# Router logits in four partition quarters and a 96-row rounded bias product in the first expert layer

## The chip, the cores and the metric

One core of a Trainium2 chip runs the whole program. The metric is the device time of one execution in microseconds (us), and the median of a few executions is compared. A change within 0.2% (3.8 us) counts as no change here.

## What is computed

The reference is a stack over 8 sequences of 512 tokens with 128 features. The part that matters here is the first expert layer, which runs twice, once before and once after a Mamba layer:

```python
gate = jnp.einsum('bsd,de->bse', x, W_gate)                # 8 experts
kth = jax.lax.top_k(gate, K)[0][..., -1:]                  # K = 2
mask = jax.nn.softmax(jnp.where(gate >= kth, gate, -jnp.inf), axis=-1)
h = jax.nn.relu(jnp.einsum('bsd,edh->bseh', x, W1) + b1)
y = jnp.einsum('bseh,ehd->bsed', h, W2) + b2
return (y * mask[..., None]).mean(axis=-2)
```

Here x is the layer norm of the stream. Every expert is computed for every token, and the mask weights the results. The bias b2 enters as the product mask · b2.

## The kernel before

`front` builds the first stage: the two runs of the expert layer (`ffn0`, called A with tiles tagged "a" and F with tiles tagged "b") and the Mamba layer M between them. The three are woven by hand. Each engine has a generator for each of A, M and F, and `weave` steps them slot by slot: A runs ahead, M begins 56 slots later, F begins at slot 110. `pace` says how many steps of A fall in a slot: 1 at first, 1 or 2 while M runs with it, 4 in 5 slots once F runs too. Every engine executes its own list strictly in that order, and waits on semaphores where it needs another engine.

One step of `ffn0` on TensorE (`pe`, lines 332 to 377) is a chunk of 128 hidden units of one expert, for 512 tokens: three rounded products (`three`, lines 123 to 125) into one of two banks, and, for the chunk of two steps before, four full-precision products of 128x128 (line 359) into an output bank. A sequence has 8 experts of 4 chunks, so 32 steps. ScalarE takes each bank through Relu (line 390); VectorE adds a finished expert's output, weighted by the mask, to the stream (line 418).

Beside these steps lie a few small ones for each sequence, at fixed places in the 32 steps. `prep_pe`, `prep_act`, `prep_dve` and `prep_pool` prepare the next sequence; the tuples `PREP_PE`, `PREP_ACT`, `PREP_DVE` and `PREP_POOL` (lines 248 and 249) say at which step each piece stands. Statistics and norm come first. TensorE then turns the normalised tokens (T, line 114). ScalarE copies the result and its rounded part (lines 283 and 287), and VectorE makes the rest (line 302, called lo). TensorE makes the router logits (line 268): for each block of 128 tokens the turned tokens are the weights of the array and the gate matrix, 8 columns, streams through. VectorE copies the logits (line 305) and makes the mask mk (lines 310 to 330) with one Exp on ScalarE (line 290).

The bias product belongs to the sequence itself. At step 2 TensorE turns the mask, 128x32, into 32 rows (line 367); ScalarE copies it (mkT, line 395); at step 6 TensorE multiplies its 32 rows (4 token blocks of 8 experts) by a block-diagonal tile of b2 in full precision (line 374), and VectorE adds the product to the stream (line 423).

All of T, logits, turned mask and bias product, of A and of F, go through one PSUM bank, number 6, called XB. `XB.free` holds the event that frees it from its last use in program order, and each new use waits for that event on TensorE. F's uses therefore wait for A's and the other way round.

At the start SyncE issues the loads: the tokens, the gate matrix, b1, four copies of b2 (line 202), then the experts' weights. GpSimd splits these into a rounded part and a rest (lines 216 and 218) before TensorE may use them.

Of the kernel before, what the change touches and what calls it, by code (L numbers as in the profile page):

```python
# [184 lines left out]
def ffn0_up(nc, S, sb, w, cleared):  # L185

    W = dict(up_hi=sb("up_hi", [P, E, HID], F32R), up_lo=sb("up_lo", [P, E, HID], F32R), dn=sb("dn", [P, E, HC, D]), wg=sb("wg", [P, E]),
             b1=sb("b1", [P, E, HC]), b1_rows=sb("b1_rows", [E * HC, P]), b2=sb("b2", [NT * E, NT * D]))
    W["small"], W["b2_ld"], W["b2_zero"] = S.dma("f0_small_loaded", 1, ("wg", "b1")), S.dma("f0_b2_loaded", NT), cleared
# [23 lines left out]
    def pool(eng):  # L213
        for e in range(E):
# [8 lines left out]
def ffn0(S, C, sb, W, tag, x_at, x_ready, acc_at, acc_ready, hbank, ybank, HB, YB, XB, late=0):  # L223
# [8 lines left out]
    lg, top = sb("lg" + tag, [P, NT, E]), sb("top" + tag, [P, NT, 8])  # L232
    sel, ex, den = sb("sel" + tag, [P, NT, E]), sb("ex" + tag, [P, NT, E]), sb("den" + tag, [P, NT])
    mk = [sb(f"mk{p}" + tag, [P, NT, E]) for p in range(2)]
    mkT = sb("mkT" + tag, [NT * E, P])
# [20 lines left out]
    def prep_pe(eng, s):  # L256
# [7 lines left out]
        if s == 0:  # L264
            eng.wait_ge(W["small"].sem, W["small"].at(0, "b1"))
        XB.wait(eng)
        for k in range(NT):
            x = eng.matmul(XB.psum[:, k * E:(k + 1) * E], xT[:, k * P:(k + 1) * P], W["wg"][:], start=True, stop=True)
        x.then_inc(pp.sem)
        XB.free = (pd.sem, pd.at(s, "lg"))  # L270
        yield

    def prep_act(eng, s):
# [14 lines left out]
        yield  # L288
        eng.wait_ge(pd.sem, pd.at(s, "sub"))
# [3 lines left out]
    def prep_dve(eng, s):  # L293
# [10 lines left out]
        eng.wait_ge(pp.sem, pp.at(s, "gate"))  # L304
        eng.tensor_copy(lg[:], XB.psum[:, 0:NT * E].rearrange("p (k e) -> p k e", e=E)).then_inc(pd.sem)
# [24 lines left out]
        eng.scalar_tensor_tensor(mk[q][:], ex[:], 0.5 / E, den[:, :, None].to_broadcast([P, NT, E]), ALU.mult, ALU.mult).then_inc(pd.sem)  # L330
        yield

    def pe(eng):
        side = Side(eng, prep_pe, PREP_PE)
        for v in SLOTS:
# [28 lines left out]
            if 0 <= s < NSEQ and j == 2:  # L364
                eng.wait_ge(pd.sem, pd.at(s, "mk"))
                XB.wait(eng)
                eng.transpose(XB.psum[0:NT * E, 0:P], mk[s % 2][:].rearrange("p k e -> p (k e)"), C["ident"][:]).then_inc(bias_p.sem)
                XB.free = (bias_a.sem, bias_a.at(s))
            if 0 <= s < NSEQ and j == HC + LEAD:
                if s == 0:  # L370
                    eng.wait_ge(W["b2_ld"].sem, W["b2_ld"].at(NT - 1))
# [3 lines left out]
                XB.free = (bias_d.sem, bias_d.at(s))  # L375
# [3 lines left out]
    def act(eng):  # L379
        side = Side(eng, prep_act, PREP_ACT)  # L380
        for v in SLOTS:
            s, j = divmod(v, NJ)
            if 0 <= v < END:
# [7 lines left out]
                if j == 2:  # L391
# [3 lines left out]
                    eng.copy(mkT[:], XB.psum[0:NT * E, 0:P]).then_inc(bias_a.sem)  # L395
# [3 lines left out]
    def dve(eng):  # L399
        side = Side(eng, prep_dve, PREP_DVE)  # L400
        for v in SLOTS:
            J = v - LEAD - late
            s, j = divmod(J, NJ)
            if 0 <= J < END:
                e, c = divmod(j, HC)
                q = s % 2
                if c == HC - 1:
# [4 lines left out]
                    elif e == 1:  # L412
                        eng.wait_ge(bias_d.sem, bias_d.at(s))
# [1840 lines left out]
```

## Time and profile before

| | us |
|---|---|
| median of three runs | 1887.43 |
| the runs | 1886.67 to 1887.50 |
| the profiled execution | 1886.88 |
| its span in the trace | 1885.1 |
| first stage, about | 0 to 1100 |

PE is TensorE's matmul row, PEld its weight loads, DVE is VectorE, ACT ScalarE, POOL GpSimd, SP SyncE. "PEclk" is the granted TensorE clock as a share of 2.4 GHz; the other level of it is 0.5. In a timeline row the first number is the start and the second the time until the last of the merged instructions ends, which for matmuls includes the pipeline's latency; the distance from start to start tells what a step costs. A full-precision product shows as two records, a rounded one as one.

### The profile page before, as it was taken

How to read it: one execution, taken by the hardware profiler on the slowest of the kernel's cores; microseconds unless marked ns; L12 is line 12 of the kernel's file. 1: busy time of each engine (PE TensorE's matmuls, PEld its weight loads, DVE VectorE, ACT ScalarE, POOL GpSimd, SP SyncE). 2: the span in 40 equal slices, each digit the busy share in tenths (PEclk: the TensorE clock that was granted, in tenths of full speed). 3: DMA queues.
4: the chain of work that ended last, by engine and by line, in shares of the span. 5: the costliest groups of instructions: out<-in, count | busy, mean ns of one | idle time of the engine just before them, and what ended most of it. 6: DMA issues, size and time to landing. Idle time of an engine off the chain costs nothing. (4 is left out here: it accounts for less than half of the span.)

```text
span 1885.1 us, 35637 instructions
## 1 busy us (share of the span) xinstructions
PE 1736.4 (92%) x12089; PEld 1507.4 (80%) x12089; DVE 1255.5 (67%) x2932; ACT 1101.3 (58%) x1937; POOL 1208.4 (64%) x1199
## 2 busy tenths in 40 slices
PE   7999898898989989988788999999899999999998
PEld 6888777787877777876567887888799999987887
DVE  2358889777797877879887437444477766656443
ACT  3476766666656766666665554343577777653442
POOL 3238787776777867779897716465556555544663
PEclk9999999999999999999889999999899999999999
DMA  5023333332223233332231501112454435201113
GB/s 148 1 75 116 101 105 94 98 97 90 97 83 112 94 104 93 93 99 85 84 95 42 151 7 50 36 48 62 137 179 140 123 114 155 68 21 39 47 50 103
DMA packets 121358, 166.71 MB, mean 88 GB/s; under 512 B 14646, under 2 KB 56604, under 8 KB 121180
## 3 DMA queue, kind: packets, MB, share of 16 engines
q1 hardware_dynamic: 114140, 148.82, 25.9%
q0 software_dynamic: 7040, 15.60, 2.6%
q8 instruction: 101, 1.65, 0.4%
q14 instruction: 77, 0.63, 0.1%
HBM read 114.17 MB, written 50.20 MB: 87 GB/s over the span
## 5 line engine op out<-in xcount | busy, mean ns | idle before, releaser
L808 POOL TENSOR_TENSOR db<-du_m,bt 128x512 f32<-128x512 f32 x256 | 328.4, 1284 | 140.9 <-DVE bank L813 140.4
L813 DVE TENSOR_TENSOR_SCAN bank<-bank,db 128x512 f32<-128x512 f32 x256 | 312.5, 1221 | 11.4 <-ACT bank L798 11.2
L839 POOL TENSOR_TENSOR y_m<-y_m,ph 128x512 f32<-128x512 f32 x240 | 313.4, 1306 | 0.3 <-DVE ph L828 0.3
L798 ACT ACTIVATE bank<-dt_m,a_neg 128x512 f32<-128x512 f32 x256 | 176.1, 688 | 84.9 <-DVE ph L828 78.9
L828 DVE TENSOR_TENSOR ph<-bank,ct 128x512 f32<-128x512 f32 x240 | 165.9, 691 | 8.6 <-POOL y_m L839 0.5
L1329 POOL TENSOR_TENSOR s_a<-s_a,mx_a 128x768 f32<-128x768 f32 x64 | 94.2, 1472 | 87.1 <-DVE mx_a L1412 87.1
L1443 PE MATMUL bank<-vb_a,pT_a 96*128 96x64 f32 x1024 | 121.6, 272 | 0.0
L1443 PEld LDWEIGHTS bank<-vb_a,pT_a 96*128 96x128 f32 x1024 | 119.6, 192 | 0.1
L359 PEld LDWEIGHTS bank<-dn,hf1b 128*128 128x128 f32 x680 | 91.2, 196 | 17.5 <-DVE x_all L418 7.8
L359 PEld LDWEIGHTS bank<-dn,hf2b 128*128 128x128 f32 x680 | 91.3, 196 | 16.4 <-DVE x_all L418 6.6
L359 PE MATMUL bank<-dn,hf1b 128*128 128x128 f32 x680 | 92.8, 281 | 7.9 <-DVE x_all L418 6.0
L359 PEld LDWEIGHTS bank<-dn,hf0b 128*128 128x128 f32 x688 | 90.6, 193 | 11.2 <-DVE x_all L418 2.7
L359 PE MATMUL bank<-dn,hf2b 128*128 128x128 f32 x680 | 92.7, 280 | 7.0 <-DVE x_all L418 4.9
L359 PEld LDWEIGHTS bank<-dn,hf1a 128*128 128x128 f32 x680 | 91.7, 196 | 8.1 <-DVE x_all L418 0.4
L359 PEld LDWEIGHTS bank<-dn,hf2a 128*128 128x128 f32 x680 | 90.7, 194 | 7.6
L359 PEld LDWEIGHTS bank<-dn,hf0a 128*128 128x128 f32 x688 | 90.0, 191 | 7.5 <-DVE x_all L418 0.2
L359 PE MATMUL bank<-dn,hf0b 128*128 128x128 f32 x688 | 92.0, 277 | 2.0 <-DVE x_all L418 1.5
L359 PE MATMUL bank<-dn,hf1a 128*128 128x128 f32 x680 | 92.1, 280 | 0.0
L359 PE MATMUL bank<-dn,hf2a 128*128 128x128 f32 x680 | 91.1, 278 | 0.0
L390 ACT ACTIVATE hf0a<-bank,b 128x512 f32<-128x512 f32 x86 | 58.9, 685 | 55.0 <-PE bank L125 54.5
L359 PE MATMUL bank<-dn,hf0a 128*128 128x128 f32 x688 | 90.6, 275 | 0.0
L390 ACT ACTIVATE hf1a<-bank,b 128x512 f32<-128x512 f32 x85 | 58.2, 685 | 53.2 <-PE bank L125 53.1
(469 smaller groups left out, 4872.9 us busy)
## 6 DMA issues: line engine op xcount, KB each, us to landing
bt<-bc_rows SPq DMA_DIRECT2D x128, 256.0 KB, 3.5
ct<-bc_rows SPq DMA_DIRECT2D x128, 256.0 KB, 3.4
sorted<-zero_row SPq DMA_DIRECT2D x64, 288.0 KB, 4.0
k_strips_a<-k_rows SPq DMA_DIRECT2D x32, 256.0 KB, 3.1
q_strips_a<-q_rows SPq DMA_DIRECT2D x32, 256.0 KB, 3.8
q_rows<-q_hi_a SPq DMA_DIRECT2D x16, 256.0 KB, 3.0
q_rows<-q_lo_a SPq DMA_DIRECT2D x16, 256.0 KB, 3.2
k_rows<-k_hi_a SPq DMA_DIRECT2D x16, 256.0 KB, 3.3
```

The lines of the kernel that those rows point to most:

```text
L359: x = eng.matmul(Y.psum[:, t], hf[r][:, t], W["dn"][:, e, c, :], start=c == 0 and k == 0, stop=c == HC - 1 and k == NT - 1, skip_group_che ...
L390: eng.activation(hf[v % NR][:], HB[hbank(v)].psum[:], ACT.Relu, bias=W["b1"][:, e, c:c + 1]).then_inc(relu.sem)
L798: eng.activation(DH[J % 2][:], dt[s % 2][:, j % NH, :], ACT.Exp, scale=a_neg[:, j % NH, j // NH:j // NH + 1]).then_inc(da_done.sem)
L808: eng.tensor_tensor(db[J % RD][:], du[s % 2][:, j % NH, :], bt[N % RB][:], ALU.mult).then_inc(db_done.sem)
L813: eng.tensor_tensor_scan(DH[J % 2][:], DH[J % 2][:], db[J % RD][:], 0.0, ALU.mult, ALU.add).then_inc(hs_done.sem)
L828: eng.tensor_tensor(out, DH[J % 2][:], ct[N % RB][:], ALU.mult).then_inc(ph_done.sem)
L839: eng.tensor_tensor(y[s % 2][:, j % NH, :], y[s % 2][:, j % NH, :], ph[J % RP][:], ALU.add).then_inc(ys_done.sem)
L1329: eng.tensor_tensor(X[:], X[:], M[:, :, None].to_broadcast([P, UB, KW]), ALU.subtract).then_inc(sub_done.sem)
L1443: x = eng.matmul(BO[:, at:at + 2 * GD], pT[u % 2][:, c * BB + j, :], vb[s % 2][:, b:NB + 1:NB - b, g * GD:(g + 1) * GD], start=True, stop= ...
```

## The change

- **Router.** The gate matrix, padded with zeros to 32 columns, becomes the weights of the array, and each token block streams through, 128 columns; block k writes its logits as rows to partitions 32k to 32k+31 of XB. ScalarE copies the 128x128 result (gT), TensorE turns it back in one transpose ("turned"), and VectorE copies the 32 useful columns out with a stride.
- **Bias.** The mask is written three times side by side, so that its transpose has 96 rows. ScalarE's copy of it rounds; VectorE replaces rows 32 to 63 by the rest of the rounding. The tile of b2 has 96 rows too: rounded, rounded, rest. One rounded product of 96 rows takes the place of the full-precision one of 32.
- **Places.** The pieces of the preparation up to the logits stand one step earlier, the pieces from the logits' copy to the mask two steps later.
- **Start.** Twelve loads of b2 instead of four, into a tile of F that is not yet in use; two GpSimd instructions make the rounded tile before the experts' weights are split; the gate matrix is loaded after a clearing, behind b1.

```diff
 def sync_small(eng):
-        eng.dma_start(W["wg"][:], w["gate"]).then_inc(W["small"].sem, 16)
         eng.dma_start(W["b1_rows"][:], w["b1"]).then_inc(W["small"].sem, 16)
-        eng.wait_ge(W["b2_zero"].sem, W["b2_zero"].at(0, "b2"))
-        for k in range(NT):
-            eng.dma_start(W["b2"][k * E:(k + 1) * E, k * D:(k + 1) * D], w["b2"]).then_inc(W["b2_ld"].sem, 16)
+        eng.wait_ge(W["b2_zero"].sem, W["b2_zero"].at(0, "zero"))
+        eng.dma_start(W["wg"][:, 0:E], w["gate"]).then_inc(W["wg_ld"].sem, 16)
+        for k in range(3 * NT):
+            eng.dma_start(W["b2_raw"][k * E:(k + 1) * E, k % NT * D:(k % NT + 1) * D], w["b2"]).then_inc(W["b2_ld"].sem, 16)
...
     def pool(eng):
+        eng.wait_ge(W["b2_ld"].sem, W["b2_ld"].at(3 * NT - 1))
+        eng.tensor_copy(W["b2"][:], W["b2_raw"][0:3 * NT * E, :]).then_inc(W["b2_zero"].sem)
+        eng.wait_ge(W["b2_zero"].sem, W["b2_zero"].at(0, "hi"))
+        eng.tensor_tensor(W["b2"][2 * NT * E:, :], W["b2_raw"][2 * NT * E:3 * NT * E, :], W["b2"][2 * NT * E:, :].bitcast(F32), ALU.subtract).then_inc(W["b2_zero"].sem)
...
-    PREP_PE, PREP_ACT, PREP_POOL = (25, 27), (24, 25, 25, 28), (23,)
-    PREP_DVE = (22, 22, 25, 27, 27, 27, 27, 29, 29, 29, 29)
+    PREP_PE, PREP_ACT, PREP_POOL = (24, 26, 28), (23, 24, 24, 26, 30), (22,)
+    PREP_DVE = (21, 21, 24, 29, 29, 29, 29, 31, 31, 31, 31)
...
         for k in range(NT):
-            x = eng.matmul(XB.psum[:, k * E:(k + 1) * E], xT[:, k * P:(k + 1) * P], W["wg"][:], start=True, stop=True)
+            x = eng.matmul(XB.psum[k * QB:(k + 1) * QB, 0:P], W["wg"][:], xT[:, k * P:(k + 1) * P], start=True, stop=True)
         x.then_inc(pp.sem)
+        XB.free = (pa.sem, pa.at(s, "gT"))
+        yield
+        XB.wait(eng)
+        eng.transpose(XB.psum[:, 0:P], gT[:], C["ident"][:]).then_inc(pp.sem)
         XB.free = (pd.sem, pd.at(s, "lg"))
...
+        eng.wait_ge(pp.sem, pp.at(s, "gate"))
+        eng.copy(gT[:], XB.psum[:, 0:P]).then_inc(pa.sem)
...
-        eng.scalar_tensor_tensor(mk[q][:], ex[:], 0.5 / E, den[:, :, None].to_broadcast([P, NT, E]), ALU.mult, ALU.mult).then_inc(pd.sem)
+        for part in range(3):
+            x = eng.scalar_tensor_tensor(mk[q][:, part, :, :], ex[:], 0.5 / E, den[:, :, None].to_broadcast([P, NT, E]), ALU.mult, ALU.mult)
+        x.then_inc(pd.sem)
...
-                eng.transpose(XB.psum[0:NT * E, 0:P], mk[s % 2][:].rearrange("p k e -> p (k e)"), C["ident"][:]).then_inc(bias_p.sem)
-                XB.free = (bias_a.sem, bias_a.at(s))
+                eng.transpose(XB.psum[0:3 * NT * E, 0:P], mk[s % 2][:].rearrange("p r k e -> p (r k e)"), C["ident"][:]).then_inc(bias_p.sem)
+                XB.free = (bias_d.sem, bias_d.at(s, "lo"))
...
-                eng.wait_ge(bias_a.sem, bias_a.at(s))
+                eng.wait_ge(bias_d.sem, bias_d.at(s, "lo"))
                 XB.wait(eng)
                 eng.matmul(XB.psum[:], mkT[:], W["b2"][:], start=True, stop=True).then_inc(bias_p.sem)
...
+                if j == 0:
+                    eng.wait_ge(bias_a.sem, bias_a.at(s))
+                    eng.tensor_tensor(mkT[NT * E:2 * NT * E, :], XB.psum[NT * E:2 * NT * E, 0:P], mkT[NT * E:2 * NT * E, :].bitcast(F32), ALU.subtract).then_inc(bias_d.sem)
```

The order of TensorE at the start of the program, before (b_rows is b1, xna the normalised tokens of A's first sequence, up_hi and up_lo the experts' first weights):

```order
L1035 MATMUL bank<-ident,b_rows 128x32
L114 MATMUL bank<-ident,xna 128x128 x4
L268 MATMUL bank<-wg,xTa 128x8 x4
L123 MATMUL bank<-xT_hi0a,up_hi 128x512
L124 MATMUL bank<-xT_lo0a,up_hi 128x512
```

And now:

```order
L1055 MATMUL bank<-ident,b_rows 128x32
L114 MATMUL bank<-ident,xna 128x128 x4
L273 MATMUL bank<-xTa,wg 32x128 x4
L278 MATMUL bank<-ident,gTa 128x128
L123 MATMUL bank<-xT_hi0a,up_hi 128x512
L124 MATMUL bank<-xT_lo0a,up_hi 128x512
```

The turning back of the logits stands in front of the first product of the experts, which cannot start before it.

TensorE where A's sixth preparation meets F's first bias product, before (dn and hf are the second weights and the Relu's results; mkTb is F's turned mask):

```order
L123 MATMUL bank<-xT_hi0b,up_hi 128x512
L124 MATMUL bank<-xT_lo0b,up_hi 128x512
L125 MATMUL bank<-xT_hi0b,up_lo 128x512
L359 MATMUL bank<-dn,hf1b 128x128 x4
L374 MATMUL bank<-b,mkTb 128x512
L123 MATMUL bank<-xT_hi0a,up_hi 128x512
L124 MATMUL bank<-xT_lo0a,up_hi 128x512
L125 MATMUL bank<-xT_hi0a,up_lo 128x512
L359 MATMUL bank<-dn,hf1a 128x128 x4
L114 MATMUL bank<-ident,xna 128x128 x4
```

And now:

```order
L375 MATMUL bank<-dn,hf0a 128x128 x4
L114 MATMUL bank<-ident,xna 128x128 x4
L123 MATMUL bank<-xT_hi0b,up_hi 128x512
L124 MATMUL bank<-xT_lo0b,up_hi 128x512
L125 MATMUL bank<-xT_hi0b,up_lo 128x512
L375 MATMUL bank<-dn,hf1b 128x128 x4
L390 MATMUL bank<-b,mkTb 128x512
L123 MATMUL bank<-xT_hi0a,up_hi 128x512
```

A's T came after F's bias product and now comes one step of F ahead of it. Both use XB, so the bias product now waits until A's turned tokens have been read (lo).

## Rows read from the trace of the kernel before

**Rows 1.** Busy us (instructions) of PE, PEld, DVE, ACT, POOL, then clock, in four stretches.
```profile
25.00:125.00 100.00, 96.08 (x618) 83.83 (x617) 34.02 (x115) 53.29 (x90) 18.29 (x33) 0.98 0.12 36
125.00:825.00 700.00, 645.77 (x3980) 545.17 (x3979) 573.37 (x1118) 464.51 (x771) 529.54 (x466) 0.98 0.32 99
825.00:1015.00 190.00, 150.84 (x830) 122.69 (x830) 168.35 (x281) 114.08 (x185) 173.08 (x147) 0.90 0.29 87
1015.00:1100.00 85.00, 83.62 (x550) 73.24 (x548) 38.65 (x151) 44.15 (x71) 46.70 (x50) 1.00 0.28 84
```
**Rows 2.** Timeline of PE, 195 to 201 us: a wait, and four records after it.
```profile
196.75 3.46 PE L634 MATMUL bank<-u_m,w_x 128*128 128x512 f32 x4 [2.81 <-DVE u_m L730]
```
**Rows 3.** The longest wait of DVE in 25 to 1040 us.
```profile
DVE x_all L418 <- PE bank L359: 136.7, 64, 8.8
```
**Rows 4.** Line 374 (bias product) alone in 125 to 825 and 825 to 1015, PE, PEld.
```profile
125.00:825.00 700.00, 11.41 (x20) 3.13 (x20) 0.98 0.32 99
825.00:1015.00 190.00, 3.36 (x6) 0.88 (x6) 0.90 0.29 87
```
**Rows 5.** Timeline of PE, 24.3 to 28.5 us: steps of A without and with a bias product.
```profile
24.41 1.05 PE L359 MATMUL bank<-dn,hf0a 128*128 128x128 f32 x8
...
25.53 0.40 PE L124 MATMUL bank<-xT_lo0a,up_hi 128*128 128x512 f32 x1
...
26.00 1.05 PE L359 MATMUL bank<-dn,hf1a 128*128 128x128 f32 x8
...
28.37 0.40 PE L124 MATMUL bank<-xT_lo0a,up_hi 128*128 128x512 f32 x1
```
**Rows 6.** Timeline of PE, 203.9 to 205.5 us: around a rounded product of 96 rows.
```profile
203.93 1.05 PE L359 MATMUL bank<-dn,hf2a 128*128 128x128 f32 x8
...
205.30 0.40 PE L124 MATMUL bank<-xT_lo1a,up_hi 128*128 128x512 f32 x1
```
**Rows 7.** Timeline of PE, 183.7 to 188.4 us: the logits between two steps of A.
```profile
186.13 1.05 PE L359 MATMUL bank<-dn,hf2a 128*128 128x128 f32 x8
187.02 0.96 PE L268 MATMUL bank<-wg,xTa 128*128 128x8 f32 x8
187.83 0.48 PE L123 MATMUL bank<-xT_hi0a,up_hi 128*128 128x512 f32 x1
```
**Rows 8.** Timeline of PE, 1405.3 to 1406.2 us: a later stage's products with 32-column weights.
```profile
1405.08 0.39 PE L1443 MATMUL bank<-vb_a,pT_a 96*128 96x64 f32 x2
1405.39 0.69 PE L1465 MATMUL bank<-fold_a,o_a 128*32 128x32 f32 x16
1406.01 0.43 PE L1398 MATMUL bank<-kT_a,qd_a 128*128 128x96 f32 x2
```
**Rows 9.** By line and form, DVE: one writing of the mask.
```profile
L330 DVE SCALAR_TENSOR_TENSOR mk1b<-exb,denb 128x32 f32<-128x32 f32 x4 | 0.8, 192 | 0.1
```
**Rows 10.** Timeline of ACT, 20 to 21.3 us: the copy of the turned mask.
```profile
20.74 0.26 ACT L395 COPY mkTa<-bank 32x128 f32<-32x128 f32 x1 [0.31 <-PE bank L367]
```
**Rows 11.** Line 305 (the logits' copy): its engine's idle time before it, in total and times.
```profile
PE bank L268: 16.4, 8
```
**Rows 12.** Timeline of PE, 536 to 540.5 us: A's transpose of the mask waits for F.
```profile
538.64 0.27 PE L367 MATMUL bank<-ident,mk0a 128*32 128x128 f32 x1 [2.42 <-DVE xT_lo0b L302]
```
**Rows 13.** Timeline of SP, 2 to 5.2 us: the issue of b2.
```profile
3.70 1.37 SPq L202 DMA_DIRECT2D b<-in_L_ffn_b  x4
```
**Rows 14.** Timeline of POOL, 0 to 60 us: the first expert's weights split.
```profile
9.49 0.61 POOL L216 CAST up_hi<-xTb 128x512 fp32r<-128x512 f32 x1
10.19 1.27 POOL L218 TENSOR_TENSOR up_lo<-xTb,up_hi 128x512 fp32r<-128x512 f32 x1
```
**Rows 15.** Timeline of PE, 11 to 19 us: the first logits and the first product.
```profile
14.38 1.85 PE L268 MATMUL bank<-wg,xTa 128*128 128x8 f32 x8 [1.98 <-DVE xT_lo0a L302]
16.08 0.77 PE L123 MATMUL bank<-xT_hi0a,up_hi 128*128 128x512 f32 x1
```
**Rows 16.** Timeline of DVE, 186.5 to 192.5 us: the copy of the logits of rows 7.
```profile
192.17 0.18 DVE L305 COPY lga<-bank 128x32 f32<-128x32 f32 x1
```

More of the change, by code:

```diff
@@ L231, in ffn0 @@
     xT_lo = [sb(f"xT_lo{p}" + tag, [P, SEQ], F32R) for p in range(2)]
-    lg, top = sb("lg" + tag, [P, NT, E]), sb("top" + tag, [P, NT, 8])
+    gT, lg, top = sb("gT" + tag, [P, P]), sb("lg" + tag, [P, NT, E]), sb("top" + tag, [P, NT, 8])
     sel, ex, den = sb("sel" + tag, [P, NT, E]), sb("ex" + tag, [P, NT, E]), sb("den" + tag, [P, NT])
-    mk = [sb(f"mk{p}" + tag, [P, NT, E]) for p in range(2)]
-    mkT = sb("mkT" + tag, [NT * E, P])
+    mk = [sb(f"mk{p}" + tag, [P, 3, NT, E]) for p in range(2)]
+    mkT = sb("mkT" + tag, [3 * NT * E, P], F32R)
     hf = [sb(f"hf{r}" + tag, [P, SEQ]) for r in range(NR)]
@@ L239, in ffn0 @@
     pd = S.count(n + "_prep_dve", NSEQ, ("stats", "mv", "lo", "lg", "top", "sel", "sub", "pick", "sum", "rec", "mk"))
-    pa = S.count(n + "_prep_act", NSEQ, ("out", "xT", "hi", "exp"))
+    pa = S.count(n + "_prep_act", NSEQ, ("out", "xT", "hi", "gT", "exp"))
     pq = S.count(n + "_prep_pool", NSEQ, ("eps", "neg", "rs", "nm"))
-    pp = S.count(n + "_prep_pe", NSEQ, ("T", "gate"))
+    pp = S.count(n + "_prep_pe", NSEQ, ("T", "gate", "turned"))
     up_done, relu, y_done = S.count(n + "_up_done", END), S.count(n + "_relu_done", END), S.count(n + "_down_done", END)
     acc_done = S.count(n + "_acc_done", NSEQ * E)
-    bias_p, bias_a, bias_d = S.count(n + "_bias_pe", NSEQ, ("T", "mm")), S.count(n + "_bias_act", NSEQ), S.count(n + "_bias_dve", NSEQ)
-    PREP_PE, PREP_ACT, PREP_POOL = (25, 27), (24, 25, 25, 28), (23,)
-    PREP_DVE = (22, 22, 25, 27, 27, 27, 27, 29, 29, 29, 29)
+    bias_p, bias_a, bias_d = S.count(n + "_bias_pe", NSEQ, ("T", "mm")), S.count(n + "_bias_act", NSEQ), S.count(n + "_bias_dve", NSEQ, ("lo", "add"))
+    PREP_PE, PREP_ACT, PREP_POOL = (24, 26, 28), (23, 24, 24, 26, 30), (22,)
+    PREP_DVE = (21, 21, 24, 29, 29, 29, 29, 31, 31, 31, 31)
     SLOTS = range(-12, END + 7)
@@ L288, in prep_act @@
         yield
+        if s >= 1:
+            eng.wait_ge(pp.sem, pp.at(s - 1, "turned"))
+        eng.wait_ge(pp.sem, pp.at(s, "gate"))
+        eng.copy(gT[:], XB.psum[:, 0:P]).then_inc(pa.sem)
+        yield
         eng.wait_ge(pd.sem, pd.at(s, "sub"))
@@ L303, in prep_dve @@
         yield
-        eng.wait_ge(pp.sem, pp.at(s, "gate"))
-        eng.tensor_copy(lg[:], XB.psum[:, 0:NT * E].rearrange("p (k e) -> p k e", e=E)).then_inc(pd.sem)
+        eng.wait_ge(pp.sem, pp.at(s, "turned"))
+        eng.tensor_copy(lg[:], XB.psum[:, 0:P].rearrange("p (k e) -> p k e", e=QB)[:, :, 0:E]).then_inc(pd.sem)
         yield
@@ L394, in act @@
                     eng.wait_ge(bias_p.sem, bias_p.at(s, "T"))
-                    eng.copy(mkT[:], XB.psum[0:NT * E, 0:P]).then_inc(bias_a.sem)
+                    eng.copy(mkT[:], XB.psum[0:3 * NT * E, 0:P]).then_inc(bias_a.sem)
             side.step(v)
@@ L437, in done @@
         return acc_done.sem, acc_done.at(s * E + E - 1)
-    return dict(pe=pe, act=act, dve=dve, pool=pool, x_read=x_read, done=done, slots=SLOTS, spent=[xT[:], hf[0][:], hf[1][:], hf[2][:]])
+    return dict(pe=pe, act=act, dve=dve, pool=pool, x_read=x_read, done=done, slots=SLOTS, rows=xn[:].rearrange("p k d -> p (k d)"), spent=[xT[:], hf[0][:], hf[1][:], hf[2][:]])
 LO = 32
@@ L937, in second @@
             return k % 2 if since >= slot_of_first(END + 2) else 1
-        padding = S.count("f0_padding_cleared", 1, ("w_x", "w_dt", "b2"))
+        padding = S.count("f0_padding_cleared", 1, ("wg", "zero", "w_x", "w_dt", "hi", "lo"))
         M = mamba(S, C, sb_scan, a, padding, x_of, lambda s: A["done"](s), x_of, lambda s: M["x_read"](s), rows_dram, DH, XM)
@@ L951, in front @@
         F = ffn0(S, C, sb, W, "b", x_of, M["done"], x_of, M["done"], lambda J: second(J, LB + J), lambda G: second(G, LB + 4 * G), HB, YB, XB)
-        W["raw"] = F["spent"]
+        W["raw"], W["b2_raw"] = F["spent"], F["rows"]
         raw_ld, split = [S.dma(f"k_raw{r}_loaded", (E + 1) * NU // 2) for r in range(4)], K["split"]
```

22 lines of the change are left out of this document (12 added, 10 removed).

## The prediction

> **What bounds the kernel now.** The change touches only the expert layer's two runs, so I first cut the trace into stretches [rows 1]. In 25 to 125 us A runs nearly alone and PE is busy 96%. In 125 to 825 all three streams run: PE 92%, DVE 82%, POOL 76%. In 825 to 1015 A is over; DVE (89%) and POOL (91%) are now above PE (79%), and the clock falls to 0.90. From 1015 to 1100 F is alone and PE is full again. PE's own waits there are single ones of few us, such as 2.81 for u_m of DVE [rows 2], while DVE waited for finished outputs of PE for 136.7 us in the stage [rows 3]. The reader is to see that PE sets the pace except in 825 to 1015, and that in the mixed stretch it is not alone: it stands idle 54 of 700 us. What PE saves is worth most of itself there, all of itself in 25 to 125 and after 1015, and nothing in 825 to 1015.
>
> There are 16 bias products, 8 sequences in each run: 10 lie in 125 to 825 and 3 in 825 to 1015 (20 and 6 records, two each) [rows 4], 2 before and 1 after. The 16 logits lie alike: 1 at the start, then 1, 11, 2 and 1.
>
> **Bias product.** From the second weights of one step to the second record of the next takes 25.53 - 24.41 = 1.12 us without it and 28.37 - 26.00 = 2.37 us with it [rows 5]: it costs 1.25 us. A rounded product of 96 rows and 512 columns stands in the Mamba layer: 205.30 - 203.93 = 1.37, so it costs 0.25 us [rows 6]. Each bias product saves 1.00 us of PE. The transpose of the mask gets 96 columns in place of 32; it stays one record of 128 columns and is costed at nothing.
>
> **Router.** Now it costs 187.83 - 187.02 = 0.81 us [rows 7]: eight records, paced by weights of 128 columns although only 8 columns stream. After, 128 columns stream in each record, and the weights have 32 columns. No row shows four different quarters in succession. One after the other, eight records of 128 columns take 0.89 us, as those of the second weights do (187.02 - 186.13) [rows 7]. Fully side by side, one quarter takes 2 x 0.11 and the other six records 0.04 each, as in the fold of the attention stage, where 16 records with 32-column weights take 1406.01 - 1405.39 = 0.62 [rows 8]: 0.45 us. I take the middle, 0.67, since the two records of one quarter must follow each other while those of the next need not wait. Entering such weights costs something too: the two records of 64 columns before the fold take 0.31, where two even of 128 take 0.22, so about 0.09 us, and I charge the same for leaving. That makes 0.85 us, bounds 0.63 to 1.07, against 0.81. Turning the logits back adds one record of 128 columns, 0.11 us. Together a sequence pays 0.15 us, from -0.07 to +0.37.
>
> The Trainium skill, page "TensorE: Matmul & The Clock Gate", Part 3, has a rule on this: products whose outputs lie in different quarters run at the same time, three of them 2.38 times as fast. The rows above are all of one quarter and show neither this nor the contrary. By the rule alone, an estimate from that page, the eight records would take 0.89 / 2.38 = 0.37 us, the sequence's router would gain 0.15 us where I have a cost of 0.15, and the sum below would be some 3 us lower, near 1876.
>
> **DVE, ACT.** DVE writes the mask twice more, at most 0.19 us each [rows 9], and makes the rest of the turned mask, 32x128, which I cost like another writing; ACT copies gT, 0.26 us as for the turned mask [rows 10]. Under PE's pace these are hidden; where DVE and POOL set the pace they are not: two sequences of F there, 2 x 3 x 0.19 = 1.1 us.
>
> **New waits and moved pieces.** DVE today sits 16.4 us before the logits' copy, 8 times, because that copy stands in the same step as the logits [rows 11]; the copy now stands a step behind the turning back, so most of this goes. In its place DVE waits at the start of each sequence for ACT's copy of the turned mask, in the same step. Behind it on DVE stand the scan and the outputs. I set the two against each other and cost them at nothing; bounds -8 and +8 on DVE, a fraction of that at the end. On PE the mask comes two steps later (3.2 us, a step of A being 26.00 - 24.41 = 1.59 [rows 5]), and its transpose still stands three steps behind. XB is held longer, which is the rival below; but one wait of 2.42 us [rows 12], A's transpose behind F's lo, should go, since F's lo now stands a slot earlier. I put it against one new wait of that size and count neither.
>
> **Start.** Eight more loads of b2, 0.34 us each [rows 13], put the experts' weights 2.7 us back on SP's queue, and POOL makes the b2 tile first, a cast and a rest of at most 0.7 and 1.27 us like those of an expert. The first expert's rest ended at 11.46 [rows 14]; with all of it it would end at 16.1, and PE wants it at 16.08 or later [rows 15]. Since b2 lands ahead of the weights, POOL's part overlaps the weights' way, and I cost it at nothing; the cover is the chain to the logits, and without it each us would be paid. The turning back stands ahead of the first product: a copy that starts 0.31 us after its matmul and takes 0.26 [rows 10], and one cold record, 0.21 (1.70 us for eight [rows 15]): 0.8 us. Against it stand up to 0.4 us from quarters side by side and up to 0.3 from b1 being loaded one place earlier. I take +0.4, bounds 0 and +1.0. Loads of later sequences, also 2.7 us back, are needed tens of us later.
>
> **Sum.** In the mixed stretch I let 0.8 of PE's time through: it is idle 54 of 700 us, and a saving just ahead of a wait for DVE or ACT is lost. Bias: 1.00 x (2 + 0.8 x 10 + 1) = -11.0. Router: 0.15 x (1 + 0.8 x 11 + 1) = +1.6. DVE work +1.1, start +0.4. Together -7.9: 1886.88 - 7.9 = 1879.0 for the profiled execution. The median of the runs is 0.55 us above that execution, so I predict **1879.5 us**, 0.4% faster.
>
> **Rivals.**
> - *Quarters side by side, and waits that go.* With the lower bound the router saves 0.07 us a sequence. If all of PE's time in the mixed stretch counts as well: 1.00 x 13 + 0.07 x 13 = 13.9, less 1.5, is 1875.0, and without the wait of 2.42 us [rows 12] 1872.6. For it: the mixed stretch is 1.22 times as long as DVE's busy time in it [rows 1], so DVE could follow. Against: PE's idle 54 us there. The quarters' part of it is what the page of the Trainium skill named above would have.
> - *Swallowed.* PE's savings in the mixed stretch meet DVE waits at once, and 0.2 of them pass: -1.00 x 5 + 0.15 x 4.2 + 1.5 = -2.9, so 1884.6, no change. For it: PE does wait there for DVE [rows 2]. Against: DVE itself waits far longer for PE [rows 3].
> - *Slower: XB between A and F.* With five uses of XB per sequence instead of four, A and F meet closer. At three places the use of one now waits for a reading of the other in the same slot: F's first bias product for A's lo, F's fourth T for A's gT, F's fourth turning back for A's copied logits. DVE can be 5.2 us behind PE (logits at 187.02, copy at 192.17) [rows 7, 16], and a wait of 2.8 us was followed by four records in 3.46 us, about 0.85 each [rows 2], where 512 columns should take four times the 0.11 of 128 columns, 0.44: the lower level of the clock, 1.2 GHz, which cost some 1.7 us. Three waits of 5.2 us, each with 1.7 of slow clock, make 21 us: 1900. It decides from 7.9 us in sum, 2.6 us a place. Against: at each place a step of the other stream, 1.6 us, lies between on PE, and the one meeting of the kind that shows a wait now costs 2.42 us [rows 12].
>
> **Chances.** Forecast and its neighbourhood (1876 to 1883.5) 0.48, first rival 0.16, swallowed 0.24, slower 0.12. The first rival and the forecast are faster by over 0.2% (3.8 us): 0.64. The swallowed case is within it: 0.24. The range reaches from the first rival's end to the swallowed case and the lower part of the slower one, 1872.5 to 1888.5, leaving out some 0.05 below and 0.1 above.
>
> **What would show it.** Line 390's product should be one record and the step around it 1.37 us, not 2.37. The step with the quarters should be 0.85 us longer than one without; 0.63 means side by side, 1.07 one after the other. DVE's idle time before the logits' copy should shrink from 16.4 us, and a like one appear before line 425. PE's idle time in the mixed stretch should not grow by more than a few us; if it grows by as much as the bias saves, the second rival holds, and if waits on TensorE at lines 390, 114 and 278 have lo, gT or lg as their releaser and last over 2.6 us, the third. The stretch 825 to 1015 should keep its length and come some 6 us sooner. I am wrong if the experts' first product starts later than 17.1 us, or if the times after 1100 us change other than by a shift.

## The result, and the profile after

The changed kernel takes 1881.92 us (median of 22 runs, 1875.39 to 1888.25), the kernel before 1887.47 (22 runs, 1880.70 to 1900.38): 0.9968 of the time, 95% interval 0.9956 to 0.9980. It is 0.3% faster; the forecast was 1879.5 us, 0.4%. The sign and the range held. The way there was not the predicted one.

Single executions differ by some 6 us, but not in the stage of the change. Its last eight records of second weights tell its end. Timeline of PE, before, then the changed kernel, then a second profiled execution of the changed kernel:

```profile
1115.31 1.06 PE L359 MATMUL bank<-dn,hf0b 128*128 128x128 f32 x8
```
```profile
1111.13 1.06 PE L375 MATMUL bank<-dn,hf0b 128*128 128x128 f32 x8
```
```profile
1111.36 1.06 PE L375 MATMUL bank<-dn,hf0b 128*128 128x128 f32 x8
```

The change gains 4.2 us there, and two executions of the same kernel agree to 0.23 us, although their spans are 1886.5 and 1880.9. So I judge steps by this row ("stage end" below; the expectations quote the start of the last of the eight, 0.8 us later) and read the median as its noisier sum with the later stages. Each kernel has one such row; that it repeats is shown for the changed kernel alone.

**The new pieces on TensorE** came out as follows. Timeline of PE, the changed kernel: the bias product, the router, the start.

```profile
23.72 0.39 PE L124 MATMUL bank<-xT_lo0a,up_hi 128*128 128x512 f32 x1
...
24.18 1.05 PE L375 MATMUL bank<-dn,hf0a 128*128 128x128 f32 x8
24.98 0.47 PE L123 MATMUL bank<-xT_hi0a,up_hi 128*128 128x512 f32 x1
25.30 0.39 PE L124 MATMUL bank<-xT_lo0a,up_hi 128*128 128x512 f32 x1
...
26.56 0.48 PE L390 MATMUL bank<-b,mkTa 96*128 96x512 f32 x1
...
27.12 0.40 PE L124 MATMUL bank<-xT_lo0a,up_hi 128*128 128x512 f32 x1
...
185.89 1.05 PE L375 MATMUL bank<-dn,hf1a 128*128 128x128 f32 x8
186.88 0.43 PE L273 MATMUL bank<-xTa,wg 128*32 128x128 f32 x8
187.23 0.50 PE L123 MATMUL bank<-xT_hi0a,up_hi 128*128 128x512 f32 x1
...
13.77 0.65 PE L273 MATMUL bank<-xTa,wg 128*32 128x128 f32 x8 [1.98 <-DVE xT_lo0a L316]
14.80 0.48 PE L278 MATMUL bank<-ident,gTa 128*128 128x128 f32 x1 [0.38 <-ACT gTa L301]
14.93 0.77 PE L123 MATMUL bank<-xT_hi0a,up_hi 128*128 128x512 f32 x1
```

A step with the bias product takes 27.12 - 25.30 = 1.82, one without 25.30 - 23.72 = 1.58: the product costs 0.24 us, against 1.25 in [rows 5]. It saves 1.01 per sequence. The logits take 187.23 - 186.88 = 0.35 instead of 0.81 [rows 7], but they begin 0.10 later behind the second weights (186.88 - 185.89 = 0.99, before 0.89). From the second weights to the first product it is 1.34 now and 1.70 before, a saving of 0.36. With the turning back between them it is 64.78 - 63.86 = 0.92 at A's second sequence, with nothing between them 24.98 - 24.18 = 0.80, so the turning back costs 0.12, and the router saves 0.24 in a sequence. The first product of the experts starts at 14.93 instead of 16.08 [rows 15], 1.15 us earlier, the first router's saving included.

With 16 bias products and 15 further routers, 16 x 1.01 + 15 x 0.24 + 1.15, some 21 us went away, and 4.2 us arrived. Busy us (instructions) of PE, PEld, DVE, ACT, POOL, then clock, before and after, over the stage:

```profile
0.00:1100.00 1100.00, 988.36 (x6032) 835.16 (x6032) 820.47 (x1687) 684.18 (x1129) 785.57 (x732) 0.97 0.30 92
```
```profile
0.00:1100.00 1100.00, 974.74 (x6058) 829.14 (x6059) 841.66 (x1745) 689.44 (x1148) 787.65 (x734) 0.96 0.30 93
...
125.00:825.00 700.00, 639.27 (x4024) 543.52 (x4023) 591.55 (x1158) 471.56 (x789) 536.00 (x471) 0.98 0.32 100
825.00:1015.00 190.00, 146.03 (x806) 119.25 (x806) 172.04 (x283) 110.65 (x181) 170.13 (x146) 0.88 0.27 83
```

PE's idle time to 1100 us rose from 1100 - 988.36 = 111.6 to 125.3 us, by 13.7; in 125 to 825 by 6.5 of these, from 54.2 [rows 1] to 60.7. The clock of 825 to 1015 fell from 0.90 [rows 1] to 0.88: a mean between 2.4 GHz and half of it, so (1 - 0.88) x 2 x 190 = 46 us at the lower level against 38. And DVE works 21.2 us longer. Waits of DVE, 25 to 1040 us, the changed kernel (us in total, times, longest), one of those for lo, and all of line 425's, whole program:

```profile
DVE xT_lo1a L316 <- ACT xT_hi1a L296: 12.7, 4, 5.6
```
```profile
  ACT mkTb L411: 5.4, 5
  ACT mkTa L411: 1.1, 1
```

The wait before the logits' copy, 16.4 us [rows 11], is 1.7 now, as predicted, and line 425 waits 6.5. PE's own waits grew mostly in front of F's first products, for Relu, from 23.4 to 33.7 us in all (with the router part alone 29.0). The largest, before, then after, 25 to 1040 us:

```profile
PE bank L123 <- ACT hf2b L390: 8.7, 7, 2.4
```
```profile
PE bank L123 <- ACT hf2b L406: 15.3, 9, 5.8
```

### The profile page after: what moved, and what is told of

Its sections match the earlier page's. It is cut to its first block and busy times, and to the rows that moved or that the text cites. A ratio compares the mean times of both kernels' runs of the same rounds, so it can differ in the third digit from the quotient of the medians.

```text
span 1886.5 us, 35727 instructions
## 1 busy us (share of the span) xinstructions
PE 1724.6 (91%) x12089; PEld 1503.3 (80%) x12089; DVE 1276.2 (68%) x2981; ACT 1105.3 (59%) x1953; POOL 1210.0 (64%) x1201
## 5 line engine op out<-in xcount | busy, mean ns | idle before, releaser
L832 DVE TENSOR_TENSOR_SCAN bank<-bank,db 128x512 f32<-128x512 f32 x256 | 312.7, 1222 | 16.4 <-ACT bank L817 15.9
L123 PE MATMUL bank<-xT_hi0b,up_hi 128*128 128x512 f32 x128 | 71.3, 557 | 22.0 <-ACT hf2b L406 11.0
```

What stands on the lines that cost most here:

```text
L123: eng.matmul(out, ahi, bhi, start=True, stop=False)
L832: eng.tensor_tensor_scan(DH[J % 2][:], DH[J % 2][:], db[J % RD][:], 0.0, ALU.mult, ALU.add).then_inc(hs_done.sem)
```

## The experiments

All at a glance; idle is 1100 us less PE's busy time in 0 to 1100, the clock is that of 825 to 1015, the ratio is to before on the same chip. "A's last" is the start of A's last product of line 123, near the end of the mixed stretch; "tail" is the time from there to the start of F's 205th product of that line, near the end of the Mamba layer.

| kernel | A's last | tail | stage end | against before | PE idle | clock | median us | ratio, 95% |
|---|---|---|---|---|---|---|---|---|
| before | 823.47 | 199.14 | 1115.31 | | 111.6 | 0.90 | 1887.47 | |
| changed | 813.48 | 204.26 | 1111.13 | -4.2 | 125.3 | 0.88 | 1881.92 | 0.9968 (0.9956 to 0.9980) |
| e3 changed again | 813.53 | 204.37 | 1111.36 | -4.0 | 125.2 | 0.88 | 1881.30 | 0.9962 (0.9949 to 0.9974) |
| e1 bias only | 816.91 | 203.20 | 1113.00 | -2.3 | 123.8 | 0.89 | 1882.59 | 0.9973 (0.9957 to 0.9989) |
| e2 router only | 813.84 | 200.13 | 1108.59 | -6.7 | 115.5 | 0.88 | 1883.83 | 0.9975 (0.9958 to 0.9993) |
| e9 bias saving alone | 817.58 | 197.64 | 1107.22 | -8.1 | 112.4 | 0.90 | 1879.80 | 0.9976 (0.9964 to 0.9988) |
| e11 bias mended | 823.13 | 196.74 | 1111.94 | -3.4 | 117.1 | 0.93 | 1881.27 | 0.9975 (0.9959 to 0.9992) |
| e6 time back | 819.15 | 202.60 | 1116.12 | +0.8 | 124.3 | 0.94 | 1885.95 | 1.0006 (0.9989 to 1.0022) |
| e5 mask once | 809.78 | 202.43 | 1106.11 | -9.2 | 117.1 | 0.87 | 1881.24 | 0.9963 (0.9944 to 0.9982) |
| e7 rest later | 810.57 | 201.08 | 1105.09 | -10.2 | 122.9 | 0.89 | 1878.55 | 0.9965 (0.9951 to 0.9980) |
| e8 once and later | 810.56 | 200.54 | 1104.95 | -10.4 | 117.3 | 0.89 | 1875.73 | 0.9957 (0.9938 to 0.9976) |
| e10 early logits | 808.76 | 204.05 | 1106.50 | -8.8 | 120.2 | 0.89 | 1875.58 | 0.9951 (0.9936 to 0.9967) |
| e12 no rest | 811.99 | 197.89 | 1103.89 | -11.4 | 118.0 | 0.89 | 1875.80 | 0.9944 (0.9923 to 0.9964) |

The intervals of most of these ratios overlap, and the medians follow the stage only loosely (the router alone: 6.7 us at the stage's end, 2.9 in the medians on its chip). In three kernels the interval leaves out the gain at the stage end: the saving alone has 2.3 to 6.8 us against 8.1, the rest later 3.8 to 9.2 against 10.2, the changed kernel run again 4.9 to 9.6 against 4.0. So what follows on the order of the kernels rests on the stage, and is not shown for the whole time.

Timeline of PE, the two ends of the tail: before, changed, bias only, bias saving alone, no rest.

```profile
823.47 0.48 PE L123 MATMUL bank<-xT_hi1a,up_hi 128*128 128x512 f32 x1
...
1022.61 0.48 PE L123 MATMUL bank<-xT_hi0b,up_hi 128*128 128x512 f32 x1
```
```profile
813.48 0.48 PE L123 MATMUL bank<-xT_hi1a,up_hi 128*128 128x512 f32 x1
...
1017.74 0.48 PE L123 MATMUL bank<-xT_hi0b,up_hi 128*128 128x512 f32 x1
```
```profile
816.91 0.48 PE L123 MATMUL bank<-xT_hi1a,up_hi 128*128 128x512 f32 x1
...
1020.11 0.48 PE L123 MATMUL bank<-xT_hi0b,up_hi 128*128 128x512 f32 x1
```
```profile
817.58 0.48 PE L123 MATMUL bank<-xT_hi1a,up_hi 128*128 128x512 f32 x1
...
1015.22 0.48 PE L123 MATMUL bank<-xT_hi0b,up_hi 128*128 128x512 f32 x1
```
```profile
811.99 0.48 PE L123 MATMUL bank<-xT_hi1a,up_hi 128*128 128x512 f32 x1
...
1009.88 0.48 PE L123 MATMUL bank<-xT_hi0b,up_hi 128*128 128x512 f32 x1
```

At A's last the changed kernel is 10.0 us ahead of before, but it does not keep this: its tail is 5.1 us longer.

### The two halves, and the change once more

The first kernel has only the bias part, the second only the router part with all the new places, the third is the changed kernel.

> Bias part of the change alone (three copies of the mask, rounded 96-row product), router and places as before. Theory A: TensorE's savings are spent on the same waits wherever they arise, and about a third of them passes (the changed kernel saved 17.8 us of TensorE's work in the first stage and gained 5.6). The bias saves 16 x 1.0 us, so 4 to 6 us faster than before, TensorE's idle time up to the last second-weight product 9 to 11 us longer than before. Theory B: the changed places (T a step earlier, mask later, Relu behind the later Exp) take back what was saved; then the bias alone passes most of its 16 us: 9 to 13 us faster than before, and idle time grows by less than 5 us.

> Router part and places of the change alone, bias product and mask as before. TensorE does 0.34 us less in each of 16 sequences, 5.4 us in all. Theory A: a third passes, 1 to 3 us faster than before. Theory B: the places cost 5 to 8 us, so 0 to 4 us slower than before, with idle time on TensorE grown by 6 us or more, most of it ahead of the first products (line 123 waiting for Relu) and of T (line 114).

> The changed kernel once more, beside the others on one chip, to see how much single executions and their stages vary. Both theories: 1877 to 1885 us, 0.2 to 0.45% faster than before on the same chip; the end of the first stage within 4 us of the 1111.9 us of the first profile.

The bias part, which takes away 16.2 of the 21 us, gains 2.3 us, less than A's 4 to 6, and idle time grows by 12.2 us, somewhat over A's 9 to 11. The router part gains 6.7 us, more than A's 1 to 3 and against B, by which the new places should cost 5 to 8. It is also more than its own saving, 15 x 0.24 and the 1.15 us of the earlier start, 4.8 us in all: some waits of TensorE are gone too. Timeline of PE, before:

```profile
507.10 0.38 PE L758 MATMUL bank<-b_two,ones 33*128 33x256 f32 x1 [1.65 <-DVE x_all L789]
...
523.28 1.12 PE L626 MATMUL bank<-hT,w_in 128*128 128x512 f32 x2 [1.05 <-DVE hT L716]
```

With [rows 12] these are three waits of 5.1 us together, and the kernel with the router part has none of them. It is 2.5 us ahead of before at F's 49th product of line 123 (499.44 before), 8.2 at the 73rd (595.02) and 9.6 at A's last; behind that it loses 2.9 again.

Theory B falls, in sum the places are no cost, and theory A falls for the router part. The two halves do not add: 2.3 and 6.7 us alone, 4.2 together. Between e2 and the changed kernel stands only the bias part, and it makes the stage 1111.13 - 1108.59 = 2.5 us **longer**, while TensorE does 16 us less. The cost must be in the bias part, or in how it meets the new places. A kernel with the whole change and T and the logits at the steps of before (e4) has no time: in that order the engines would wait for one another for ever. So T's place was never moved by itself.

### Where in the bias part

Four kernels on the changed one. The mask written once, with TensorE making the three copies of its rows in three quarters:

```diff
-        for part in range(3):
-            x = eng.scalar_tensor_tensor(mk[q][:, part, :, :], ex[:], 0.5 / E, den[:, :, None].to_broadcast([P, NT, E]), ALU.mult, ALU.mult)
-        x.then_inc(pd.sem)
+        eng.scalar_tensor_tensor(mk[q][:], ex[:], 0.5 / E, den[:, :, None].to_broadcast([P, NT, E]), ALU.mult, ALU.mult).then_inc(pd.sem)
...
-                eng.transpose(XB.psum[0:3 * NT * E, 0:P], mk[s % 2][:].rearrange("p r k e -> p (r k e)"), C["ident"][:]).then_inc(bias_p.sem)
+                for r in range(3):
+                    x = eng.matmul(XB.psum[r * NT * E:(r + 1) * NT * E, 0:P], mk[s % 2][:].rearrange("p k e -> p (k e)"), C["ident"][:], start=True, stop=True)
+                x.then_inc(bias_p.sem)
```

> The changed kernel, but VectorE writes the mask once, and TensorE makes its 96 turned rows by three products of 32-column weights in three quarters. VectorE does 2 x 0.19 us less per sequence (6.1 us in all), TensorE 0.1 to 0.4 us more (2 to 6 us). Theory V: VectorE's added work is what the saved TensorE time ran into, so the first stage ends 3 to 6 us before the 1111.9 of the changed kernel. Theory P: what a little work on VectorE costs is hidden, and the waits come from the order of the pieces and from Relu; then the first stage ends within 2 us of 1111.9, or up to 4 later by TensorE's added work.

The rest one step later on VectorE, and then both edits together:

```diff
-                if j == 0:
+                if j == 1:
                     eng.wait_ge(bias_a.sem, bias_a.at(s))
```

> The changed kernel with the rest of the turned mask (line 425) one step later on VectorE, so that ScalarE's copy is done when VectorE comes to it; everything else is unchanged. If VectorE's wait there (4.5 us in 4 places in 25 to 1040 us) is part of the price: the first stage ends 1 to 4 us before 1111.9. If it isn't: within 1 us of it, or up to 3 later, since bank XB is held a step longer and T waits for it.

> Both of the two edits before: the mask written once, and its rest a step later. Theory V: 4 to 9 us before 1111.9 at the end of the first stage, 1872 to 1878 us in all. Theory P: within 3 us of 1111.9.

And the changed kernel with TensorE's time put back:

```diff
-                eng.matmul(XB.psum[:], mkT[:], W["b2"][:], start=True, stop=True).then_inc(bias_p.sem)
+                for _ in range(5):
+                    x = eng.matmul(XB.psum[:], mkT[:], W["b2"][:], start=True, stop=True)
+                x.then_inc(bias_p.sem)
```

> The changed kernel with its bias product made five times over (the same product into the same bank): 4 x 0.25 = 1.0 us of TensorE's time back in each sequence, 16 us in all, about what the change took away. If the saved time is swallowed by waits and by the lower clock: the first stage ends 0 to 5 us after 1111.9, and TensorE's idle time there falls from 125.3 us by 8 or more. If TensorE sets the pace as the prediction had it (0.8 of it passes in the mixed stretch, all of it outside): 10 to 13 us after.

Timeline of PE, the kernel with the rest later:

```profile
1105.09 1.06 PE L375 MATMUL bank<-dn,hf0b 128*128 128x128 f32 x8
```

One line of code, moved by one step, gains 6.0 us, more than the 1 to 4 expected. The waits at line 425 of the kernel with the rest later:

```profile
its engine sat idle before it (us, times) until:
  ACT mkTa L411: 1.5, 1
who waited for it (us, times):
  PE bank L273: 1.1, 1
  PE bank L383: 1.1, 1
```

F's five waits of 5.4 us are gone, and the longer hold of XB costs TensorE two waits of 1.1. So holding XB longer is not the price by itself: here it is held longer still, and the stage is shorter. The mask written once gains 5.0 us, as theory V had it, though line 425 keeps its waits there (5.8 us for F, 1.7 for A). But both together gain 6.2, not 11: either edit takes away nearly all of the same cost. Why one suffices is open.

Timeline of PE with the time put back, and its windows of 125 to 825 and 825 to 1015:

```profile
25.26 0.39 PE L124 MATMUL bank<-xT_lo0a,up_hi 128*128 128x512 f32 x1
...
26.54 1.41 PE L391 MATMUL bank<-b,mkTa 96*128 96x512 f32 x5
...
28.02 0.40 PE L124 MATMUL bank<-xT_lo0a,up_hi 128*128 128x512 f32 x1
...
1116.12 1.06 PE L375 MATMUL bank<-dn,hf0b 128*128 128x128 f32 x8
```
```profile
125.00:825.00 700.00, 644.31 (x4046) 546.85 (x4045) 588.27 (x1155) 471.04 (x787) 532.38 (x469) 0.98 0.32 100
825.00:1015.00 190.00, 142.97 (x832) 116.00 (x831) 175.68 (x284) 110.08 (x182) 173.22 (x148) 0.94 0.28 84
```

A step with the products takes 2.76, 0.94 more than in the changed kernel, 15.0 us in 16 sequences. The stage ends 5.0 us later, so 0.33 of TensorE's time passes. I expected the other two thirds to come out of its idle time, 8 us or more; idle fell by 1.0 only. That sum hides two stretches. In 125 to 825 idle time fell from 60.7 to 55.7 us, as expected, and A's last comes 5.7 us later. In 825 to 1015 it rose from 44.0 to 47.0, and the granted **clock** is 0.94 instead of 0.88, 23 us at the lower level instead of 46. Those 23 us are worth up to 11 us of TensorE's time; the tail, with added products in it too, is 1.7 us shorter.

This is one pair of kernels. That more work on TensorE raises the clock is not shown in general: e11 does less on TensorE than before and has 0.93 against 0.90, and the others, with more or less work, lie between 0.87 and 0.90.

### The saving without its cost, and what else could be mended

Only TensorE's saving, without the added work on VectorE (and with the rests left out of what is computed): first on the kernel before (e9), then with the router part (e12, the third expectation). The second expectation is that of the bias part with both edits of the last section, on the kernel before (e11).

```diff
-    mkT = sb("mkT" + tag, [3 * NT * E, P], F32R)
+    mkT = sb("mkT" + tag, [NT * E, P], F32R)
...
-                if j == 0:
-                    eng.wait_ge(bias_a.sem, bias_a.at(s))
-                    eng.tensor_tensor(mkT[NT * E:2 * NT * E, :], XB.psum[NT * E:2 * NT * E, 0:P], mkT[NT * E:2 * NT * E, :].bitcast(F32), ALU.subtract).then_inc(bias_d.sem)
```

> The bias part alone (router and places of before) without its cost on VectorE: one writing of the mask, and one rounded product of its 32 rows with rounded second biases; the rests are left out of the computation. TensorE saves the same 1.0 us per sequence, VectorE does nothing more. Theory V (VectorE's added work and wait are what the bias's saving ran into): the first stage ends 6 to 12 us before the 1116.1 of before, against 2.3 us with the bias part as it is in the change. Theory S (a saving on TensorE is swallowed by waits and the lower clock, whatever VectorE does): 0 to 4 us before 1116.1.

> The bias part alone with the mask written once, turned by three products into three quarters, and its rest a step later on VectorE. TensorE saves 0.6 to 0.9 us per sequence. Theory V: the first stage ends 4 to 10 us before 1116.1. Theory S: 0 to 4 us before.

> The whole change without what its bias part adds on VectorE: one writing of the mask and one rounded product of its 32 rows with rounded second biases; both rests are left out of the computation. Theory V (VectorE's work and wait for the rest are what the saving ran into): the gains of the router part (6.7 us at the end of the first stage) and of the saving alone (8.1 us) nearly add, and the first stage ends at 1100 to 1104. Theory S (the saving meets other waits and the lower clock anyway): 1105 to 1110, no better than with the mask written once and its rest a step later (1105.7).

Timeline of PE, the saving alone:

```profile
26.98 0.40 PE L124 MATMUL bank<-xT_lo0a,up_hi 128*128 128x512 f32 x1
...
28.43 0.50 PE L379 MATMUL bank<-b,mkTa 32*128 32x512 f32 x1
...
29.20 0.39 PE L124 MATMUL bank<-xT_lo0a,up_hi 128*128 128x512 f32 x1
```

This step takes 29.20 - 26.98 = 2.22, one without the product 1.59: a rounded product of 32 rows costs 0.63 us here, where the one of 96 rows costs 0.24. So these two kernels save 0.62 us per sequence, 9.9 in all, and not the 16 of the expectation.

The saving alone gains 8.1 us, in V's range, 0.82 of what it takes away; the bias part as it stands gains 2.3 of 16.2. The two part in the tail: at A's last they are 5.9 and 6.6 us ahead of before, and then the tail is 197.64 and 203.20 us. The kernels with the router part do the same: with no rest 197.89, as changed 204.26. So 5.6 and 6.4 us of the 5.8 and 7.2 that VectorE's part and the hold of XB cost at the stage's end arise in the tail, the stretch where VectorE and GpSimd are busier than TensorE. At A's last this second pair differs less: as changed it is 0.4 us ahead of the router part alone, with no rest 1.9. Either edit of the last section takes back a part of it there (202.43 with the mask once, 201.08 with the rest later). How much of it is VectorE's added time, and how much the streams' meeting in another order, is not shown: below, one move of small pieces makes a tail 3.5 us longer.

The mended bias part on the places of before gains only 3.4, S's case, and idle time there is 5.5 us longer than before. Its tail is short, 196.74, but at A's last it is 0.3 us ahead, where the bias part as it stands is 6.6 ahead. Why is open. With the router part and no rest, the stage ends at 1103.89 (1104.7 by the expectations' count), between both theories. Timeline of PE:

```profile
1103.89 1.06 PE L373 MATMUL bank<-dn,hf0b 128*128 128x128 f32 x8
```

The last kernel moves the turned logits and what follows them up to the subtraction:

```diff
-    PREP_PE, PREP_ACT, PREP_POOL = (24, 26, 28), (23, 24, 24, 26, 30), (22,)
-    PREP_DVE = (21, 21, 24, 29, 29, 29, 29, 31, 31, 31, 31)
+    PREP_PE, PREP_ACT, PREP_POOL = (24, 26, 27), (23, 24, 24, 26, 30), (22,)
+    PREP_DVE = (21, 21, 24, 28, 28, 28, 28, 31, 31, 31, 31)
```

> The mask written once and its rest a step later, as before; and the turning back and the logits' copy, maximum, selection and subtraction one step earlier, so that ScalarE's Exp no longer waits for VectorE (16.3 us in 6 places in 25 to 1040 us) in front of Relu. If that wait is a cause of TensorE's waits for Relu (29.8 us ahead of F's first products): the first stage ends 2 to 6 us before 1105.7, with those waits at 25 us or less. If not: within 2 us of 1105.7, or up to 4 later, since VectorE then waits for the turned logits.

Exp then waits for VectorE once, 2.8 us, instead of 11 times, 24.1 us, in the whole program. But F's first products wait for Relu 29.3 us in 25 to 1040 us, with 28.9 in the kernel with both edits, and the stage ends 1.6 us later. Exp's wait was not their cause. At A's last this kernel is 1.8 us ahead of the one with both edits, and its tail is 3.5 us longer.

The kernel with the mask once and the rest later, run again with more rounds:

> The mask written once and its rest a step later, once more and with more rounds: the first stage ends within 0.5 us of 1105.7, and the time is 0.35 to 0.55% below before, against 0.32% for the changed kernel.

Its median is 1877.98 us, ratio 0.9950 (0.9931 to 0.9969), within the expectation. Its profiled execution took 5850.7 us, three times the others, and gives no stage end, so that half is untested. So this version stands at 0.4 to 0.5% below before, against 0.3% for the change; its stage is 6.2 us shorter than that of the change. The ratios' intervals overlap.

## Why the prediction was right, and where it was wrong

By the stage ends the result comes apart in three steps: the router part 1115.31 to 1108.59, -6.7; a bias product of 32 rows without VectorE's part, to 1103.89, -4.7; three mask writings, the rest, the hold of XB and the cheaper product of 96 rows, to 1111.13, +7.2. In sum -4.2, where the prediction had -7.9. In another order the steps differ (bias part first -2.3, router then -1.9), so they hold for this one. Its terms against these:

- **Bias product, saving of 1.00 each: right**, 1.01. Its share at the end was wrong: 0.8 of it in the mixed stretch and all outside made -11.0. The saving alone on the kernel before does pass nearly so, 8.1 of 9.9 us (0.82); on top of the router part it is 4.7 of 9.9 (0.47), back in the other direction 0.33, and with VectorE's part on the kernel before 0.14. Up to A's last, with 12 of the products, 5.9 of 7.4 us arrive alone, but 1.9 of 7.4 on top of the router part, and of the changed kernel's 12.1 only 0.4: the router part is 9.6 us ahead there, and the bias part hardly adds to it. So the idle 54 of 700 us, from which the share was taken, do not set it: it changes with what else the kernel does.
- **Router, +1.6: wrong in sign**, a mis-sized term. I put 0.67 + 0.18 for the logits, with entering and leaving, lower bound 0.63, against 0.81. From the second weights to the first product, less the 0.80 of a step without, they take 0.54 now, and took 0.90: the 0.81 left out the entering of before, and the 0.89 for eight records held it (they take 0.80). The eight records of four different quarters take 0.35 where the bound had 0.45. The Trainium skill, page "TensorE: Matmul & The Clock Gate", Part 3, gives 2.38 for three quarters; the 0.37 us that I worked out from it and set aside agrees with the 0.35 of the row. At the end the part brought 6.7 us, 1.9 more than it saves, because waits went as well (e2).
- **Start, +0.4: wrong in sign**, 1.15 us earlier: the logits alone give 16.08 - 14.38 = 1.70 before against 14.93 - 13.77 = 1.16 with the turning back, and these begin 0.61 earlier. POOL's first split was no limit.
- **VectorE, +1.1, and "the two waits set against each other, nothing": the step that failed.** I priced VectorE's work where DVE and POOL set the pace at 1.1 us. VectorE's part and the hold of XB cost 5.6 and 6.4 us in the tail, 5.8 and 7.2 at the end (e1 against e9, the changed kernel against e12), although TensorE does 6 us less with them. At A's last the changed kernel was 10.0 us ahead, where I had some 6; 5.8 of these were lost behind it. Of the waits, the logits' did go, 16.4 to 1.7; line 425 waited 6.5 instead, and the waits for lo grew from 14.0 to 32.2 us in all, which I had not foreseen. Those for lo did no harm that shows, since the router part has them too (32.5 us) and gained 6.7. Moving line 425 by one step gains 6.0, half of it in the tail. A wait in an engine's order is not paid by its length: the mask written once gains 5.0 and keeps the waits. What stood behind them on VectorE (the scan and the outputs) was named in the prediction, and not priced.
- **Work on VectorE: mis-sized as well.** I counted 0.19 us for each further mask, in two sequences. See the last section for what a writing takes. Of the 21.2 us that VectorE works longer, 13.8 come with the router part alone.

The rivals: the *first* had the quarters side by side, rightly, and the wait of [rows 12] going, rightly, with two more; TensorE's whole saving passing, wrongly. The *swallowed* one was right for the bias part on top of the router part, of whose 12.1 us 0.4 show at A's last; idle time in the mixed stretch, its test, grew by 6.5 us, about half of that. But VectorE's u_m, which it named, had no part in the changed kernel: 18.6 us before and after (23.2 with the bias part alone). The *third* needed waits of 2.6 us at three places. Line 390 waits 0.50 us for lo at the one it began with, line 278 waits 1.2 us in all (for its own copy), and line 114 never for lo, gT or lg of A or F: it is out. That the median came within 2.4 us of the forecast is in part luck, since errors cancelled: router and start came out at -6.7 where I had +2.0, the bias part with its work on VectorE at +2.5 where I had -9.9.

Of what I asked the profile to show, the bias product as one record and the shrunken wait of VectorE came, the quarters' step went below even its side-by-side mark, and the first product came earlier than the limit of 17.1. "PE's idle time in the mixed stretch should not grow by more than a few us" failed with 6.5 us (13.7 in all). The stretch behind A came 10.0 us sooner, where I had 6, but did not keep its length (5.1 us more), and lost clock. That the later stages only shift could not be seen in a single execution: they vary by more than the change.

## What to carry to other kernels

Where several streams share the engines, time taken from the busiest one reaches the end by a share that the rest of the kernel decides (here 0.14 to 0.82 of a bias product's), so ask first what small work the change adds to the next engine, above all in the stretch where that engine sets the pace: one instruction moved by a step was worth more here than 16 us of TensorE's work. Eight records with 32 columns of weights take 0.35 us when their outputs lie in four quarters, against 0.80 for eight of 128 columns; look for that before rounding. Judge a change inside one stage by that stage's last row, which repeated to 0.2 us in the one pair here, and not by single totals that vary by 6.

## What was not expected of the hardware

**The first writing of a mask on VectorE takes 0.19 us or about 0.77**, by what GpSimd does, and three of the further writings take 1.3. By line, DVE, before [rows 9] and after (4 masks, each written three times, with the mean of all; the others have 281 to 416):

```profile
L345 DVE SCALAR_TENSOR_TENSOR mk0b<-exb,denb 128x32 f32<-128x32 f32 x12 | 5.0, 467 | 0.1
```

In the kernel with the router part alone, where the mask is written once at the new step, one still takes 0.76 us in the mean of four:

```profile
L339 DVE SCALAR_TENSOR_TENSOR mk0b<-exb,denb 128x32 f32<-128x32 f32 x4 | 3.0, 762 | 0.1
```

With the bias part alone, three writings at the old step, 14 of 16 first ones take 0.19; in the changed kernel 11 of 16 take 0.72 to 0.78. So it is the place, not the threefold writing. Timelines of POOL and of DVE in the changed kernel:

```profile
134.60 1.28 POOL L827 TENSOR_TENSOR db<-du_m,bt 128x512 f32<-128x512 f32 x1 [3.52 <-DVE bank L832]
135.83 1.29 POOL L858 TENSOR_TENSOR y_m<-y_m,ph 128x512 f32<-128x512 f32 x1
```
```profile
135.16 0.77 DVE L335 TENSOR_TENSOR exa<-exa,sela 128x32 f32<-128x32 f32 x1
135.96 0.19 DVE L338 TENSOR_REDUCE dena<-exa 128x4 f32<-128x32 f32 x1
...
136.40 0.98 DVE L345 SCALAR_TENSOR_TENSOR mk0a<-exa,dena 128x32 f32<-128x32 f32 x3
```

The two DVE instructions that read two tiles are long: line 335 ends at 135.93, just after POOL's first instruction ends at 135.88, and the first writing of line 345, 0.77 long, ends at 137.17, just after POOL's second at 137.12; the reduction and the reciprocal between, with one tile each, keep 0.19 and 0.18. The Trainium skill, page "SBUF — State Buffer", section "SBUF: two separate sides", has the rule: an operation of VectorE with two inputs in SBUF and one of GpSimd that reads SBUF exclude each other for a whole instruction. The rows agree with it. No run moved only this piece, and the router part, which has it too, gained 6.7 us all the same; what it costs at the end is open.
